# Second attention of a fused kernel: a loop of one group, q and k projected, evicted and rotated in turn, rows turned between conditioning and projection

**Profile.** The page is one execution under the profiler, slowest core; times in us unless marked ns, Lnnn a source line. Parts: engine busy times, 40 slices in busy tenths (PEclk is TensorE's granted clock), DMA queues, the critical chain, the costliest instruction groups (busy, mean ns, idle before and its releaser), DMA issues. The chain is left out here.

```text
span 1395.4 us, 36886 instructions
## 1 busy us (share of the span) xinstructions
PE 1307.0 (94%) x14806; PEld 1055.5 (76%) x14806; DVE 930.4 (67%) x1822; ACT 518.5 (37%) x1202; POOL 567.4 (41%) x624
## 2 busy tenths in 40 slices
PE   4999999999999999999999989999997789997997
PEld 3788888888888888888878868788775567775665
DVE  3888778887888787788786673343423346666886
ACT  3344444444444444444454222222322223222442
POOL 1756655556665566655565222221312111112111
PEclk9999999999999999999999999999998889997998
DMA  6000000000000000000011120000001700001610
GB/s 201 6 13 13 13 13 14 19 25 13 13 13 13 28 13 13 13 16 22 13 43 58 61 62 1 0 1 0 0 0 65 223 23 0 0 0 40 193 50 23
DMA packets 35536, 46.47 MB, mean 33 GB/s; under 512 B 7214, under 2 KB 24840, under 8 KB 35272
## 3 DMA queue, kind: packets, MB, share of 16 engines
q1 hardware_dynamic: 33048, 43.81, 10.4%
q10 hardware_dynamic: 2272, 0.52, 0.2%
q0 software_dynamic: 80, 0.26, 0.1%
HBM read 42.22 MB, written 2.36 MB: 32 GB/s over the span
## 5 line engine op out<-in xcount | busy, mean ns | idle before, releaser
L448 PE MATMUL OE<-w_o,ogT_s 128*128 128x256 f32 x512 | 137.7, 392 | 0.0
L907 POOL TENSOR_TENSOR hs_lo<-work,hs_hi 128x512 fp32r<-128x512 f32 x44 | 57.9, 1317 | 178.4 <-ACT hs_hi L1209 178.4
L250 POOL TENSOR_TENSOR turned<-raw 128x512 f32<-128x512 f32 x62 | 78.8, 1272 | 121.5 <-DVE raw L683 121.5
L708 DVE RECIPROCAL enz<-SC 128x128 f32<-128x128 f32 x128 | 121.1, 947 | 2.0 <-PE SC L396 1.9
L291 POOL TENSOR_TENSOR exz<-ex,enz 128x256 f32<-128x256 f32 x64 | 47.5, 742 | 132.4 <-ACT ex L611 132.4
L339 PE MATMUL PJ<-hs_hi,w_hi 128*128 128x512 f32 x248 | 101.3, 408 | 0.0
L350 PE MATMUL PJ<-w_hi,hs_hi 128*128 128x512 f32 x256 | 100.6, 393 | 0.0
L350 PE MATMUL PJ<-w_lo,hs_hi 128*128 128x512 f32 x256 | 100.1, 391 | 0.0
L350 PE MATMUL PJ<-w_hi,hs_lo 128*128 128x512 f32 x256 | 99.8, 390 | 0.0
L339 PE MATMUL PJ<-hs_lo,w_hi 128*128 128x512 f32 x248 | 97.2, 392 | 0.0
L339 PE MATMUL PJ<-hs_hi,w_lo 128*128 128x512 f32 x248 | 96.9, 391 | 0.0
(11 more groups left out here) (409 smaller groups left out, 3477.5 us busy)
## 6 DMA issues: line engine op xcount, KB each, us to landing
we_ring<-in_we SPq DMA_DIRECT2D x64, 256.0 KB, 3.1
w_raw<-in_w_slices SPq DMA_DIRECT2D x64, 128.0 KB, 2.5
xres<-in_x SPq DMA_DIRECT2D x2, 1024.0 KB, 8.3
turned<-in_w_slices SPq DMA_DIRECT2D x4, 512.0 KB, 4.4
w_o<-in_wo SPq DMA_DIRECT2D x4, 512.0 KB, 5.2
out_rows<-xres SPq DMA_DIRECT2D x16, 128.0 KB, 1.7
w1r<-in_w1i SPq DMA_DIRECT2D x1, 1408.0 KB, 6.5
raw<-in_w SPq DMA_DIRECT2D x2, 682.0 KB
```

The source lines that it names most:

```text
L250: pool.tensor_tensor(to[:, 0, :], x1c[:, :], x2s[:, :], ALU.subtract)
L448: m = pe.matmul(OE[:, SW:SW + D], ogT_s[:, i % 2, h * P:(h + 1) * P], w_o[i // G % 2][:, h, :], start=(h == 0), stop=(h == HQ - 1))
L708: dve.reciprocal(enz[:, cols], SC[:, SW:2 * SW][:, cols]).then_inc(z_rec, 1)
L907: eng.tensor_tensor(hT[1][s, m % 2, :], h[s, m % 2, :], hT[0][s, m % 2, :].bitcast(F32), ALU.subtract).then_inc(second, 1)
```

**Starting point.**

| what | value |
|---|---|
| time, median of 3 runs | 1397.94 us (1395.5 to 1398.98) |
| the profiled execution: its own time, and its span | 1397.21 us, 1395.4 us |
| TensorE matmul, weight load | 94%, 76% of the span |
| VectorE, ScalarE, GpSimd | 67%, 37%, 41% of the span |
| 1152 to 1200 us: TensorE, VectorE, ScalarE, GpSimd busy | 45.45, 30.44, 13.78, 8.04 us of 48 |
| granted TensorE clock, 1092 to 1104, 1104 to 1152, 1152 to 1200 us | 0.72, 0.86, 1.00 |

**Reference program.**

```python
x = x + attn(cond(x, W, A, Bm, scalings, idx), W_qkv, b_qkv, W_dense, b_dense)

def cond(x, W, A, Bm, scalings, idx):              # x: (64, 32, 256)
    H = einsum('btd,od->bto', x, W)
    xa = einsum('btd,brd->btr', x, A[idx])         # rank 16, 8 choices
    return H + einsum('btr,bor->bto', xa, Bm[idx]) * scalings[idx][:, None, None]

def attn(h, W_qkv, b_qkv, W_dense, b_dense):       # 16 heads of 16
    q, k, v = split_heads(h @ W_qkv + b_qkv)
    q, k = rotate_first_4(q), rotate_first_4(k)
    p = softmax(causal(q @ k.T / 4))
    return (p @ v) @ W_dense + b_dense
```

**Modification.** TensorE's loop holds one step. The projection of q and k is split: q goes to its bank, k to the left half of the bank in which k is later turned, and each half is evicted by VectorE and rotated by GpSimd with instructions of its own. The rows of group g + 2 are turned into the right half of that same bank, before the projection instead of behind the dense product. v has one buffer: ScalarE copies the product into a staging tile, and GpSimd adds the bias from there into the buffer once the group before has been used; VectorE's addition for v is gone.

```diff
@@ -1482,7 +1482,7 @@
...
-        v = sb("v3", [P, 2, D])
+        v_new, v = sb("v3_new", [P, D]), sb("v3", [P, D])
...
@@ -1529,24 +1530,37 @@
 
             def front(g):
 
-                pool.wait_ge(qk_add, g + 1)
-                rot = qk[:, :, 0:4]
-                swapped = rot.rearrange("p h (s d) -> p h s d", s=2)[:, :, ::-1, :]
-                cos = rcos_s[:, :].unsqueeze(1).to_broadcast([P, 2 * NH, 4])
-                sin = rsin_s[:, :].rearrange("p (s d) -> p s d", s=2).unsqueeze(1).to_broadcast([P, 2 * NH, 2, 2])
-                pool.tensor_tensor(r1[:, :, :], rot, cos, ALU.mult).then_inc(r_cos, 1)
-                pool.tensor_tensor(r2[:, :, :].rearrange("p h (s d) -> p h s d", s=2), swapped, sin, ALU.mult).then_inc(r_sin, 1)
-                pool.wait_ge(r_cos, g + 1)
-                pool.wait_ge(r_sin, g + 1)
-                pool.tensor_tensor(rot, r1[:, :, :], r2[:, :, :], ALU.add).then_inc(r_sum, 1)
+                cos = rcos_s[:, :].unsqueeze(1).to_broadcast([P, NH, 4])
+                sin = rsin_s[:, :].rearrange("p (s d) -> p s d", s=2).unsqueeze(1).to_broadcast([P, NH, 2, 2])
+                for n in range(2):
+                    own = slice(n * NH, (n + 1) * NH)
+                    rot = qk[:, own, 0:4]
+                    swapped = rot.rearrange("p h (s d) -> p h s d", s=2)[:, :, ::-1, :]
+                    pool.wait_ge(qk_add, g * 2 + n + 1)
+                    pool.tensor_tensor(r1[:, own, :], rot, cos, ALU.mult).then_inc(r_cos, 1)
+                    pool.tensor_tensor(r2[:, own, :].rearrange("p h (s d) -> p h s d", s=2), swapped, sin, ALU.mult).then_inc(r_sin, 1)
+                    pool.wait_ge(r_cos, g * 2 + n + 1)
+                    pool.wait_ge(r_sin, g * 2 + n + 1)
+                    pool.tensor_tensor(rot, r1[:, own, :], r2[:, own, :], ALU.add).then_inc(r_sum, 1)
 
             def bias(g):
                 pool.wait_ge(x_copy, g + 1)
                 xr = xres[:, ds(g, 1), :].rearrange("p a d -> p (a d)")
                 pool.tensor_tensor(xr, xr, bden_s[:, :], ALU.add).then_inc(b_add, 1)
 
-            with pool.Fori(0, G) as g:
+            def move(g, first=False):
+
+                if not first:
+                    pool.wait_ge(o_mm, g)
+                pool.wait_ge(v_ev, g + 1)
+                pool.tensor_tensor(v[:, :], v_new[:, :], bqkv_s[:, 2 * D:3 * D], ALU.add).then_inc(v_move, 1)
+
+            front(0)
+            move(0, first=True)
+            bias(0)
+            with pool.Fori(1, G) as g:
                 front(g)
+                move(g)
                 bias(g)
 
             pool.wait_ge(following_in, 16 * (len(last.loads) - 2))
@@ -1563,11 +1577,12 @@
 
         @block.tensor
         def _(pe):
-            def turn_x(g):
+            def turn_x(g, first=False):
                 pe.wait_ge(x_copy, g + 1)
-                pe.wait_ge(v_add, g)
+                if not first:
+                    pe.wait_ge(kT_ev, g - 1)
                 for c in range(KD):
-                    m = pe.transpose(A[:, c * P:(c + 1) * P], x_st[:, c * P:(c + 1) * P], k.ident[:, :])
+                    m = pe.transpose(KT[:, D + c * P:D + (c + 1) * P], x_st[:, c * P:(c + 1) * P], k.ident[:, :])
                 m.then_inc(xT_tr, 1)
 
...
@@ -1575,8 +1590,10 @@
                 pe.wait_ge(kT_ev, g + 1)
                 pe.wait_ge(s_cut, g)
 
-            def rank(g):
+            def rank(g, first=False):
                 pe.wait_ge(xT_ev, g + 1)
+                if not first:
+                    pe.wait_ge(v_ev, g)
                 for c in range(KD):
                     m = pe.matmul(A[:, 0:P], aa_s[:, c, :], xT[:, c, :], start=(c == 0), stop=(c == KD - 1))
                 m.then_inc(a_mm, 1)
@@ -1590,26 +1607,28 @@
                     m = pe.matmul(A[:, cols], bm_s[:, cols], am_[:, :], start=False, stop=True)
                 m.then_inc(c_mm, 1)
 
-            def project(g):
+            def project(g, far=True):
                 pe.wait_ge(cT_ev, g + 1)
                 pe.wait_ge(qT_ev, g)
-                for c in range(KD):
-                    m = pe.matmul(QK[:, :], cT[:, c, :], wqkv_s[:, c, 0:2 * D], start=(c == 0), stop=(c == KD - 1))
-                    if c == KD - 1:
-                        m.then_inc(qk_mm, 1)
+                for n, bank in enumerate((QK, KT)):
+                    if n == 1 and far:
+                        pe.wait_ge(xT_ev, g + 2)
+                    elif n == 1:
+                        pe.wait_ge(kT_ev, g)
+                    for c in range(KD):
+                        m = pe.matmul(bank[:, 0:D], cT[:, c, :], wqkv_s[:, c, n * D:(n + 1) * D], start=(c == 0), stop=(c == KD - 1))
+                    m.then_inc(qk_mm, 1)
                 for c in range(KD):
                     m = pe.matmul(A[:, 0:D], cT[:, c, :], wqkv_s[:, c, 2 * D:3 * D], start=(c == 0), stop=(c == KD - 1))
                 m.then_inc(v_mm, 1)
 
             def turn_qk(g, then=True):
-                pe.wait_ge(r_sum, g + 1)
                 for n, (bank, done) in enumerate(((QK, qT_tr), (KT, kT_tr))):
-                    if n == 1:
-                        pe.wait_ge(kT_ev, g)
+                    pe.wait_ge(r_sum, g * 2 + n + 1)
                     for a in range(4):
                         if then and n == 1 and a == 3:
                             pe.wait_ge(e_tr, g)
-                            pe.wait_ge(v_add, g)
+                            pe.wait_ge(v_move, g)
                             pe.wait_ge(y_add, g - 1)
                         src = qk[:, n * NH + 4 * a:n * NH + 4 * a + 4, :].rearrange("p h d -> p (h d)")
                         m = pe.transpose(bank[:, a * P:(a + 1) * P], src, k.ident[:, :])
...
@@ -1649,43 +1668,42 @@
                     m = pe.matmul(O[:, 0:D], oT[:, c, :], wden_s[:, c, :], start=(c == 0), stop=(c == KD - 1))
                 m.then_inc(y_mm, 1)
 
-            def step(g, e, prev=True, far=True):
+            def step(g, prev=True, far=True):
 
                 condition(g + 1)
                 if prev:
                     turn_o(g - 1)
-                project(g + 1)
+                if far:
+                    turn_x(g + 2)
+                project(g + 1, far)
                 if prev:
                     dense(g - 1)
-                if far:
-                    turn_x(g + 2)
                 turn_qk(g + 1)
-                values(g, e)
+                values(g)
                 scores_ready(g + 1)
                 if far:
                     rank(g + 2)
                 scores(g + 1)
 
-            turn_x(0)
-            rank(0)
+            turn_x(0, first=True)
+            rank(0, first=True)
             condition(0)
+            turn_x(1, first=True)
             project(0)
             turn_qk(0, then=False)
-            turn_x(1)
             rank(1)
             scores_ready(0)
             scores(0)
-            step(0, 0, prev=False)
-            step(1, 1)
-            with pe.Fori(1, G // 2 - 1) as i:
-                step(i * 2, 0)
-                step(i * 2 + 1, 1)
-            step(G - 2, 0, far=False)
+            step(0, prev=False)
+            with pe.Fori(1, G - 2) as g:
+                step(g)
+            step(G - 2, far=False)
             turn_o(G - 2)
             dense(G - 2)
             pe.wait_ge(e_tr, G)
             pe.wait_ge(y_add, G - 1)
-            values(G - 1, 1)
+            pe.wait_ge(v_move, G)
+            values(G - 1)
             turn_o(G - 1)
             dense(G - 1)
 
@@ -1697,7 +1715,7 @@
 
             def xT_out(g):
                 act.wait_ge(xT_tr, g + 1)
-                act.activation(xT[:, :, :].rearrange("p c r -> p (c r)"), A[:, 0:D], ACT.Copy).then_inc(xT_ev, 1)
+                act.activation(xT[:, :, :].rearrange("p c r -> p (c r)"), KT[:, D:2 * D], ACT.Copy).then_inc(xT_ev, 1)
 
             def c_out(g):
                 act.wait_ge(c_mm, g + 1)
@@ -1709,6 +1727,12 @@
                     act.wait_ge(s_mm, g)
                     act.activation(t_[:, :, :].rearrange("p c r -> p (c r)"), bank[:, :], ACT.Copy).then_inc(ev, 1)
 
+            def v_out(g, first=False):
+                act.wait_ge(v_mm, g + 1)
+                if not first:
+                    act.wait_ge(v_move, g)
+                act.activation(v_new[:, :], A[:, 0:D], ACT.Copy).then_inc(v_ev, 1)
+
             def soft(g):
                 act.wait_ge(s_sub, g + 1)
                 act.activation(ex[:, :, :], sh[:, :, :], ACT.Exp, scale=HD ** -0.5).then_inc(s_exp, 1)
@@ -1721,9 +1745,10 @@
                 c_out(g + 1)
                 if prev:
                     oT_out(g - 1)
-                soft(g)
                 if far:
                     xT_out(g + 2)
+                soft(g)
+                v_out(g + 1)
                 qk_out(g + 1)
                 if farther:
                     x_out(g + 3)
@@ -1732,8 +1757,9 @@
             xT_out(0)
             x_out(1)
             c_out(0)
+            xT_out(1)
+            v_out(0, first=True)
```

(22 more changed lines are left out.)

**Predicted.** TensorE was taken to set the step, lengthened by code run for the first time and by waits inside a step. 1397.9 - 7.0 - 4.3 + 2.5 = 1389.1 us, stated as 1389, between 1382 and 1396.

**After the run.** The kernel now needs 1.3% less time.

| kernel | time, median | ratio to before, 95% interval |
|---|---|---|
| before | 1398.46 us (1395.5 to 1399.5) | |
| changed | 1379.62 us (1376.09 to 1382.99) | 0.9865 [0.9847, 0.9884] |

The profiled execution of the changed kernel is the shortest of its four (1376.09 us), so its rows show a little more than the medians: its span is 21.2 us shorter than that of before.

A forecast was written before the change was run, and what follows sets the result against it.

The forecast's parts named there:

- the second term: TensorE's step in the loop: two waits gone, 4.3 us over ten steps, against 2.5 us for seven more jumps back.
- The copies: TensorE's first passes: two of four written-out copies gone, steps 2 and 3 run code already used, worth 7.0 us.
- The wait for the rotation: Inside TensorE's step: the wait for GpSimd's rotation, 0.3 us in each of 10 steps, expected gone.
- The jump: At the end of TensorE's loop: the jump back comes 12 times instead of 5, at 0.36 us each, 2.5 us more.
- the wait for the conditioned rows: Inside TensorE's step: 0.33 us in the four steps that follow the loop's jump, expected gone.
- The opposite case: TensorE's loop: 12 jumps stop 1 us each, adding 10.2; savings halve to 3.5 and 2.2; near 1402; slower 0.06.

**Why it was more than forecast.**

The forecast had two terms: 7.0 us for two copies of TensorE's step that no longer run for the first time, and a net 1.8 us for the shorter step (two waits of 4.3 us in all gone, less 2.5 for more jumps), so 1389. The kernel took 1379.62, 18.8 us less than before. Direction and causes were right; the second term was mis-sized, and with it the sum. The measured gain is in two nearly equal parts: some 9.2 us for the copies and some 8.9 for the shorter step.

**The copies: right, a little small.** With two copies of the step put back ahead of the loop, everything else as changed, the kernel took 1388.81 us: they are worth 9.2 us, forecast 7.0. Code comes in packets of 16 KB, 10 before and 6 now over the first passes; TensorE stops, in the kernel before six times for 1.2 to 2.2 us among the short products of the values and scores, each time with such a packet begun 2 to 3.5 us before it goes on. These stops are 11.3 us, most of the 17.6 us that the four steps with code run for the first time took over four running ones; and near the ends of three of these stops the clock fell to the lower level for some 6.8 us. The Trainium skill, "Runtime: NRT & Kernel Launch", section "Instruction fetch mechanics", says that code comes in 16 KiB blocks of 256 instructions through a queue of the engine's own, and that crossing a block is mostly hidden. The packets of 16 KB agree with it, but 11.3 us were not hidden here. Loads that run beside the first passes are not the cause of their price: with the expert matrices held back until five groups were done, the kernel before took 1397.43 us, ratio 0.9999.

**The step: forecast 1.8 us, measured about 8.9.** This is the step that failed. With as many written-out copies as before and the new order (q and k split, the rows turned ahead of the projection), the kernel took 1388.81 us against 1397.67, and a running step, one of the loop behind its first pass, takes 10.10 us instead of 10.49 and 10.85 in turn. By these rows it is 14 steps at 0.57 (10.67 to 10.10), 8.0 us. TensorE in a step of the kernel before, with a jump in it, and in one of the changed kernel, from the turning of the output to that of q (start, duration):

```profile
1189.42 0.38 PE L1643 MATMUL O<-ident,o 128*128 128x128 f32 x2
1190.13 1.98 PE L1597 MATMUL QK<-raw,cT 128*128 128x512 f32 x4 [0.34 <-ACT cT L1704]
...
1192.81 1.03 PE L1649 MATMUL O<-raw,oT 128*128 128x256 f32 x4
1193.74 0.41 PE L1570 MATMUL A<-ident,x_st 128*128 128x128 f32 x2
1194.46 0.66 PE L1615 MATMUL QK<-ident,qk 128*128 128x128 f32 x4 [0.30 <-POOL qk L1541]
```

```profile
1152.22 0.38 PE L1662 MATMUL O<-ident,o 128*128 128x128 f32 x2
1152.44 0.38 PE L1585 MATMUL KT<-ident,x_st 128*128 128x128 f32 x2
1152.86 1.13 PE L1619 MATMUL QK<-raw,cT 128*128 128x256 f32 x4
...
1155.56 1.03 PE L1668 MATMUL O<-raw,oT 128*128 128x256 f32 x4
1156.42 0.60 PE L1634 MATMUL QK<-ident,qk 128*128 128x128 f32 x4
```

From the dense product (its start) to the turning of q it was 1.65 us and is 0.86: 0.79 less in every step, and this is what shortened it: the longer wait for the rotation is gone, and the turning of the rows with it. Against that stand the jump, now in every step and not in every second (0.14 in the mean), and 0.09 us more from the turning of q to the values. The rows now stand where TensorE waited for the conditioned rows anyway: from the turning of the output to the projection it was 0.71 us (0.56 in a step without a jump) and is 0.64 with the rows turned in it. Three errors made the term too small:
- The wait for the rotation was taken from the idle column, 0.30 us. The ends of products are modelled, and the column can show too little: in a loop of one step, splitting q and k cuts the time from the turning of the rows to that of q from 0.77 to 0.22 us, 0.55, where the column says 0.39. That the turning of the rows itself (0.22 us) would move into another wait was given no price.
- The jump was charged at the 0.36 us between the two step lengths, and part of that is the wait for the conditioned rows, which the same sum had just written off. By starts, a step with a jump is 0.28 us longer from the scores to the conditioning, 0.15 from the turning of the output to the projection, and 0.08 shorter in the conditioning.
- It was counted for ten steps. The steps that run code for the first time are shortened too (the four first steps take 57.94 us in the new order with all copies, and took 60.33), so it is 14.

**Which part of the order.** The chain that set the step was projection, eviction and rotation of q and k as one piece: 4.32 us from the start of the projection to the turning of q. The loop of one step in the old order, with one buffer for v, took 1395.33 us. Turning the rows before the projection brought it to 1394.51 only, not clear of noise, since TensorE then stands before the rotation instead (0.61 us for 0.39). Splitting q and k brought it to 1384.64, and both to 1379.62. So the loop by itself gave 2.3 us, the split 10.7 more, and the rows another 5.0 once q and k were split: 18.0 of the 18.8, the rest being the kernel before, which took 0.8 us less beside these runs. The order in which one counts matters: the two copies are worth 9.2 us in the new order, but with the old order the loop's change is worth 2.3. Some 2 us of the difference are the running step, 10.83 instead of 10.67, since each jump there lengthens the wait for the conditioned rows; most of the rest lies in the two first passes that are left, which cost more there, and why they do is open.

**The opposite case** of the forecast was that every jump of the short loop stops for code by 1 us. It doesn't: TensorE's idle time at 12 jumps is 2.6 us, and no packet of code comes while the loop runs.

**Open.** In the profiled executions the two first passes that are left cost 4.4 us over two running steps in the changed kernel, 8.8 with the split alone and 11.2 in the old order, with the same six packets of code. Part of it is the clock (0.96 granted over 1082 to 1122 us, 0.79 and 0.83 in the others). Each is one execution, that of the changed kernel its shortest, so the medians may put less between them. Whether the order itself does that, or where the ends of the code blocks happen to fall in the step, was not tried. Some 3 of the 5.0 us that the rows brought lie there, since the running step fell by only 0.14, 2.0 us in 14 steps.

**What to carry to other kernels.**

Price a reordering by the distance between the starts of two instructions on the engine that sets the step, not by the idle column alone, and never count one wait twice, once as a wait and once inside the price of the jump that lengthens it. Where two producers feed the engine in turn, freeing it from one only moves it to the next: cut the longest chain (here by splitting the piece in two) before filling the other gap. A written-out copy of a step full of short products, run once, cost 4 to 5 us here.

**What was not expected of the hardware.**

- A jump back of TensorE's loop, with no packet of code coming, cost 0.22 us of idle time (0.28 from start to start), 2.6 us for 12 jumps, in a loop of one step of some 300 products and as many weight loads.
- Waiting for code in 16 KB packets stopped TensorE for 1.0 to 2.9 us at a time, mostly in runs of short products. With the DMA engines busy (0.73) six stops of the kernel before took 11.3 us, and 9.2 with them idle (0.01); its time was the same.
- Near the end of such a stop the clock may fall to the lower level, for 3.4 to 6.8 us: conditioning then takes 1.22 us where it takes 0.71. The kernel before at step 1, then the changed kernel at step 0, where a stop of 1.42 us left the clock up, and last a step of its running loop, where the clock fell with no stop but the jump (from 1211.3 us, for 3.5 us). What decides it is open.

```profile
1113.75 0.90 PE L1621 MATMUL S<-kT,qT 16*32 16x32 f32 x65 [2.11 <-issue]
1114.58 1.22 PE L1589 MATMUL A<-xT,raw 128*128 128x128 f32 x4
```

```profile
1096.51 0.35 PE L1640 MATMUL S<-kT,qT 16*32 16x32 f32 x30 [1.42 <-issue]
1096.83 0.71 PE L1606 MATMUL A<-xT,raw 128*128 128x128 f32 x4
```

```profile
1211.45 1.22 PE L1606 MATMUL A<-xT,raw 128*128 128x128 f32 x4 [0.22 <-issue]
```
